# Routing tokens to experts group by group, with fixed regions of rows, in a vision tower with a mixture of experts

**Profile.** One profiled execution on the slowest core, in us unless ns is written; L12 is line 12 of the kernel. 1 busy time (PEld: TensorE's weight loads), 2 busy tenths in 40 slices (PEclk: granted clock), 3 DMA queues, 4 the chain that ended last, 5 costly groups with the idle time before them and its releaser, 6 DMA issues. The chain is left out here.

```text
span 1011.0 us, 20038 instructions
## 1 busy us (share of the span) xinstructions
PE 901.5 (89%) x5990; PEld 830.5 (82%) x5991; DVE 593.9 (59%) x1216; ACT 485.1 (48%) x997; POOL 325.4 (32%) x415
## 2 busy tenths in 40 slices
PE   5888999999999999986848899968999999999993
PEld 3667888788788878875747899968999999999993
DVE  3777678686767768674428777743444444444341
ACT  4554363544535463542233455524555555555551
POOL 3012130311213020221210577702444454544453
PEclk9998999999999999998769999978999999999997
DMA  8630030201103030200134477851333333333332
GB/s 282 274 105 1 1 111 0 93 16 39 70 0 109 0 109 0 78 16 17 32 123 144 155 228 232 263 172 25 52 48 56 49 47 51 47 51 55 47 47 23
DMA packets 56648, 82.57 MB, mean 82 GB/s; under 512 B 10411, under 2 KB 45836, under 8 KB 55564
## 3 DMA queue, kind: packets, MB, share of 16 engines
q1 hardware_dynamic: 41164, 63.46, 19.6%
q0 software_dynamic: 15456, 18.75, 10.7%
HBM read 55.58 MB, written 31.41 MB: 86 GB/s over the span
## 5 line engine op out<-in xcount | busy, mean ns | idle before, releaser
L1512 POOL DMA_INDIRECT out<-y_slot,tokens x78 | 126.6, 1623 | 101.8 <-ACT y_slot L1584 68.5
L1687 PE MATMUL psum<-w_sb,h_t 128*128 x936 | 158.4, 327 | 0.0
L1687 PEld LDWEIGHTS psum<-w_sb,h_t 128*128 128x128 f32 x936 | 151.2, 191 | 0.0
L114 PE MATMUL psum<-x_t_hi,ws_hi 128*128 128x256 f32 x330 | 102.4, 310 | 23.4 <-DVE hs_lo L1731 7.8
L114 PE MATMUL psum<-x_t_rest,ws_rest 97*128 97x256 f32 x330 | 95.9, 291 | 0.0
L114 PE MATMUL psum<-x_t_hi,ws_lo 128*128 128x256 f32 x330 | 95.7, 290 | 0.0
L114 PE MATMUL psum<-x_t_lo,ws_hi 128*128 128x256 f32 x330 | 95.6, 290 | 0.0
L114 PE MATMUL psum<-x_t_both,ws_both 128*128 128x256 f32 x330 | 95.5, 289 | 0.0
L114 PEld LDWEIGHTS psum<-x_t_hi,ws_hi 128*128 128x128 f32 x330 | 65.7, 199 | 25.5 <-issue 16.2
L399 POOL TENSOR_TENSOR coef<-coef,minus_half 128x4 f32<-128x4 f32 x8 | 8.2, 1021 | 242.3 <-DVE coef L1077 242.3
L1859 DVE TENSOR_SCALAR h_t<-psum 128x512 f32<-128x512 f32 x39 | 27.0, 692 | 85.2 <-PE psum L114 85.2
(11 more groups left out here) (260 smaller groups left out, 2478.1 us busy)
## 6 DMA issues: line engine op xcount, KB each, us to landing
w_sb<-patches SPq DMA_DIRECT2D x7, 1536.0 KB, 6.9
h_t<-w SPq DMA_DIRECT2D x24, 384.0 KB
slot_rows<-pad_rows SPq DMA_DIRECT2D x1, 7760.0 KB
routing<-slot_rows SPq DMA_DIRECT2D x40, 194.0 KB, 2.7
w_sb<-w POOLq DMA_DIRECT2D x8, 576.0 KB, 6.3
h_of_groups<-h SPq DMA_DIRECT2D x8, 384.0 KB, 2.5
w_sb<-x SPq DMA_DIRECT2D x8, 384.0 KB, 3.0
h_t<-h_of_groups SPq DMA_DIRECT2D x16, 192.0 KB, 3.7
```

What stands on the lines that cost most here:

```text
L114: m = pe.matmul(out, stationary[i], moving[i], start=(i == 0), stop=(i == 4))
L1512: pool.indirect_dma_start(out=d["out"], out_offset=bass.IndirectOffsetOnAxis(ap=tokens[:, j:j + 1], axis=0), in_=y_slot[:, j, 1, :], in_of ...
L1687: m = pe.matmul(psum[:, 5 + j, 0:EMB], h_t[:, par, c, P * j:P * j + P], w2[:, bass.ds(e, 1), c, :].rearrange("p a n -> p (a n)"), start=(c ...
```

**Starting point.**

| | us |
|---|---|
| median of 3 runs | 1009.15 (1007.72 to 1012.03) |
| span of the profiled execution | 1011.0 |
| TensorE busy in the span | 901.5 |
| VectorE busy | 593.9 |
| ScalarE busy | 485.1 |
| GpSimd busy | 325.4 |

**Task.**

```python
xf = x.reshape(-1, Dx)                       # 4096 x 192
logits = xf @ Wr.T                           # 8 experts
topv, idx = jax.lax.top_k(logits, K)         # K = 2
gate_k = jax.nn.softmax(topv, axis=-1)
gates = jnp.zeros((T, logits.shape[-1]), x.dtype).at[jnp.arange(T)[:, None], idx].add(gate_k)
h = jax.nn.relu(jnp.einsum('td,ehd->teh', xf, W1) + b1)     # 768 hidden
y = jnp.einsum('teh,edh->ted', h, W2) + b2
moe = jnp.einsum('te,ted->td', gates, y)
sh = jax.nn.relu(xf @ sW1.T + sb1) @ sW2.T + sb2
out = moe + 0.1 * K * sh
```

**Patch.** The routing moves into the front's pipeline: the pick of two experts, the ranks by two matmuls and the rows are computed for 512 tokens at a time (tiles of 128x32 instead of 128x256), two groups behind the group in work, and the last group's routing runs at the start of the shared stage. Each expert gets a fixed region of 4096 rows in DRAM, so that a token's row does not depend on the counts of later groups. GpSimd copies x3 twice (once for each choice), adds gate and token number, and scatters 8 times a group. The regions' pad rows (32768 rows instead of 10240) are written in 8 pieces. After the last group a table gives each slot its expert and the row at which it starts, and the loads of the slots read that row from the table. The loads of the second weights change their order and place.

```diff
-QUARTERS = 4
-QT = NT // QUARTERS
+REGION = T
+PIECE = REGION // G
...
-    d["slot_rows"] = nc.dram_tensor("slot_rows", [(SLOTS + 1) * SLOT, ROW], F32, kind="Internal").ap()
+    d["slot_rows"] = nc.dram_tensor("slot_rows", [NE * REGION + SLOT, ROW], F32, kind="Internal").ap()
...
+def pick(dve, link, r, iota, k):
+    link(dve.tensor_reduce(r.top[:, k, :], r.logits[:], AX.X, ALU.max))
+    link(dve.tensor_tensor(r.place[:], r.logits[:], by_expert(r.top[:, k, :]), ALU.is_lt))
+    link(dve.scalar_tensor_tensor(r.place[:], r.place[:], float(NE), by_token(iota), ALU.mult, ALU.add))
+    link(dve.tensor_reduce(r.at_expert[:], r.place[:], AX.X, ALU.min))
+    link(dve.tensor_tensor(r.chosen[:, k], by_token(iota), by_expert(r.at_expert[:]), ALU.is_equal))
+def pick_first(dve, link, r, iota):
+    pick(dve, link, r, iota, 0)
+    link(dve.scalar_tensor_tensor(r.logits[:], r.chosen[:, 0], -FAR, r.logits[:], ALU.mult, ALU.add))
+def pick_second(dve, link, r, iota, gap_ready, mask_ready):
+    pick(dve, link, r, iota, 1)
+    dve.tensor_tensor(r.gap[:], r.top[:, 1, :], r.top[:, 0, :], ALU.subtract).then_inc(gap_ready, 1)
+    dve.tensor_tensor(r.mask[:], r.chosen[:, 0], r.chosen[:, 1], ALU.add).then_inc(mask_ready, 1)
+def place_tokens(dve, link, r, ranks, totals, ranks_read):
+    for t in range(SUB):
+        link(dve.tensor_tensor(r.before[:, t + 1, :], r.before[:, t, :], totals[:, t, :], ALU.add))
+    dve.tensor_tensor(r.place[:], ranks, r.before[:, 0:SUB, :], ALU.add).then_inc(ranks_read, 1)
+def rows_and_gates(dve, link, r, ranks_read, n_read, rows_ready, gates_ready):
+    dve.wait_ge(ranks_read, n_read)
+    link(dve.tensor_tensor(r.by_k[:], r.chosen[:], r.place[:].unsqueeze(1).broadcast_to([P, TOPK, SUB, NE]), ALU.mult))
+    link(dve.tensor_reduce(r.rows_f[:], r.by_k[:], AX.X, ALU.add))
+    dve.tensor_copy(r.rows[:], r.rows_f[:]).then_inc(rows_ready, 1)
+    link(dve.tensor_copy(r.before[:, 0, :], r.before[:, SUB, :]))
+    link(dve.tensor_scalar(r.gap[:], r.gate[:, 2, :], 1.0, None, ALU.add))
+    link(dve.reciprocal(r.gate[:, 0, :], r.gap[:]))
+    dve.tensor_tensor(r.gate[:, 1, :], r.gate[:, 2, :], r.gate[:, 0, :], ALU.mult).then_inc(gates_ready, 1)
+LINKS = 6 + 5 + 4 + 5
+def count_ranks(pe, psum, r, tri, ones, done):
+    flat = r.mask[:].rearrange("p t e -> p (t e)")
+    pe.matmul(psum[:, 0:SUB * NE], tri, flat, start=True, stop=True)
+    pe.matmul(psum[:, SUB * NE:2 * SUB * NE], ones, flat, start=True, stop=True).then_inc(done, 1)
+def send_rows(pool, d, r, sent):
+    for k in range(TOPK):
+        for t in range(SUB):
+            pool.indirect_dma_start(out=d["slot_rows"], out_offset=bass.IndirectOffsetOnAxis(ap=r.rows[:, k, t:t + 1], axis=0),
+                                    in_=r.rows_of_x[:, k, t, :], in_offset=None).then_inc(sent, 16)
...
         def store_x3(g):
-            sp.wait_ge(x3_ready, SUB * g + SUB)
-            sp.dma_start(x3_all[:, bass.ds(SUB * g, SUB), 0:EMB], x3[:]).then_inc(x3_kept, 16)
             sp.wait_ge(x3_t_ready, 2 * g + 2)
             for j, n in ((0, P), (1, TAIL)):
                 sp.dma_start(d["x3t"][bass.ds(g, 1), 0:n, j, :].rearrange("a p t -> p (a t)"), x3_t[0:n, j, :]).then_inc(x3_t_kept, 16)
+        def fill_pads(g):
+            regions = d["slot_rows"][0:NE * REGION, :].rearrange("(e p) w -> e p w", p=REGION)
+            piece = regions[:, bass.ds(PIECE * g, PIECE), :].rearrange("e (a p) w -> a e (p w)", a=16)
+            pads = d["pad_rows"].rearrange("(a p) w -> a (p w)", a=16).unsqueeze(1).broadcast_to([16, NE, PIECE // 16 * ROW])
+            sp.wait_ge(pads_in, 16 * g + 16)
+            sp.dma_start(piece, pads).then_inc(pads_in, 16)
...
-        sp.dma_start(d["slot_rows"].rearrange("(s p) w -> s p w", p=SLOT),
-                     d["pad_rows"].unsqueeze(0).broadcast_to([SLOTS + 1, SLOT, ROW])).then_inc(pads_in, 16)
-        sp.dma_start(x3_all[:, :, EMB + 1:EMB + 2], d["token_ids"].unsqueeze(2),
-                     allow_slow_non_contiguous=True).then_inc(pads_in, 16)
+        sp.dma_start(d["slot_rows"][NE * REGION:, :].rearrange("(a p) w -> a (p w)", a=16),
+                     d["pad_rows"][0:SLOT, :].rearrange("(a p) w -> a (p w)", a=16)).then_inc(pads_in, 16)
+        fill_pads(0)
         load_patches(2)
         with sp.Fori(0, G - 3) as g:
             store_h2(g)
             load_patches(g + 3)
+            fill_pads(g + 1)
...
+        def copy_rows(g):
+            pool.wait_ge(x3_ready, SUB * g + SUB)
+            least(pool, sent, SENT * g)
+            apart(pool, pool_passed)
+            pool.tensor_copy(r.rows_of_x[:, :, :, 0:EMB], x3.unsqueeze(1).broadcast_to([P, TOPK, SUB, EMB])).then_inc(x_copied, 1)
+            ids = r.token_ids[:, bass.ds(SUB * g, SUB)].unsqueeze(1).broadcast_to([P, TOPK, SUB])
+            pool.tensor_copy(r.rows_of_x[:, :, :, EMB + 1], ids).then_inc(x_copied, 1)
+        def dispatch(g):
+            pool.wait_ge(rows_ready, g + 1)
+            pool.wait_ge(gates_ready, g + 1)
+            apart(pool, pool_passed)
+            pool.tensor_copy(r.rows_of_x[:, :, :, EMB], r.gate[:, 0:TOPK, :]).then_inc(x_copied, 1)
+            pool.wait_ge(x_copied, 3 * g + 3)
+            pool.wait_ge(pads_in, 16 * g + 32)
+            apart(pool, pool_passed)
+            send_rows(pool, d, r, sent)
         def both(g, more):
+            routed = not isinstance(g, int) or g > 1
+            if routed:
+                copy_rows(g - 2)
             add_b_gau(g - 1)
             coef1(g)
             coef2_of(g - 1)
             rope_second(g)
+            if routed:
+                dispatch(g - 2)
...
         def back(g):
+            copy_rows(g - 1)
             add_b_gau(g)
+            dispatch(g - 1)
             coef2_of(g)
+            pool.wait_ge(sent, SENT * (G - 1))
...
-            least(act, x3_kept, 16 * g)
+            least(act, x_copied, 3 * g - 1)
...
             att_t_out(g, 3)
+            if not isinstance(g, int) or g > 1:
+                gate_exp(g - 2)
...
+            if not isinstance(g, int) or g > 1:
+                rank(g - 2)
...
             probs_t_out(g, 3)
             silu(b, 8)
+            routed = not isinstance(g, int) or g > 1
             if more:
                 split_patches(g + 1, (2, 4))
             gate_out(b, 0)
             normalise(g, 3)
+            if routed:
+                route_first(g - 2)
             if more:
                 split_patches(g + 1, (4, 6))
             gate_out(b, 1)
             gate_out(b, 2)
+            if routed:
+                route_second(g - 2)
             for s in range(SUB):
                 moments1(g, s)
             moments1_end(g, 16 * g - 8)
             if more:
                 tok_lo_out(g + 1, 0)
+            if routed:
+                route_places(g - 2)
             if more:
                 tok_lo_out(g + 1, 1)
             xn_out(g)
...
+            if routed:
+                route_rows(g - 2)
...
-            for k in range(6, 9):
-                silu(g, k)
+            silu(g, 6)
+            route_first(g - 1)
+            silu(g, 7)
+            route_second(g - 1)
+            silu(g, 8)
+            route_places(g - 1)
+            route_rows(g - 1)
             for c in range(EC):
                 gate_out(g, c)
...
+            row = sp.value_load(slot_row[0:1, bass.ds(s, 1)], min_val=0, max_val=NE * REGION)
+            sp.dma_start(x_slot[:, par], d["slot_rows"][bass.ds(row, SLOT), :].rearrange("(j p) w -> p j w", p=P)).then_inc(x_slot_in[par], 16)
...
-        def dispatch(k, q):
-            for t in range(QT * q, QT * q + QT):
-                pool.indirect_dma_start(out=d["slot_rows"], out_offset=bass.IndirectOffsetOnAxis(ap=rows[:, k, t:t + 1], axis=0),
-                                        in_=x3_all[:, t, :], in_offset=None).then_inc(dispatched[q], 16)
-        behind = -(-NT * ROW // (HK * EMB))
-        freed = [min(QT * q * ROW // (HK * EMB), behind) for q in range(QUARTERS)] + [behind]
+        pool.tensor_copy(r.rows_of_x[:, :, :, 0:EMB], r.x3.unsqueeze(1).broadcast_to([P, TOPK, SUB, EMB])).then_inc(x_copied, 1)
+        ids = r.token_ids[:, NT - SUB:NT].unsqueeze(1).broadcast_to([P, TOPK, SUB])
+        pool.tensor_copy(r.rows_of_x[:, :, :, EMB + 1], ids).then_inc(x_copied, 1)
+        load_w2((2, 3, 4))
+        pool.wait_ge(rows_ready, 1)
+        pool.wait_ge(gates_ready, 1)
+        pool.tensor_copy(r.rows_of_x[:, :, :, EMB], r.gate[:, 0:TOPK, :]).then_inc(x_copied, 1)
+        pool.wait_ge(x_copied, 3)
+        send_rows(pool, d, r, sent)
         pool.wait_ge(shared_hi, 3)
         pool.wait_ge(shared_lo, 3)
-        load_w2(range(behind, NE))
-        pool.wait_ge(rows_ready, 1)
-        pool.wait_ge(gates_ready, 1)
-        pool.tensor_copy(x3_all[:, :, EMB], gate[:, 0, :]).then_inc(gate_set, 1)
-        pool.wait_ge(gate_set, 1)
-        for q in range(QUARTERS + 2):
-            if q < QUARTERS:
-                dispatch(0, q)
-            if 0 <= q - 1 < QUARTERS:
```

(141 more changed lines are left out.)

86 lines of the change are left out of this document (55 added, 31 removed).

**Outcome.** Slower: a run takes 0.85% more time than it did.

| | before | after |
|---|---|---|
| median, us | 1009.69 (1002.53 to 1012.03, 8 runs) | 1016.9 (1014.43 to 1019.5, 8 runs) |
| span of the profiled execution, us | 1011.0 | 1014.4 |

The changed kernel is slower: ratio of all runs 1.0085, 95% interval 1.0061 to 1.0109 (the medians alone differ by 7.2 us, 0.7%). The trace shown of the kernel before is of an execution near the longest of its times, so the spans differ by only 3.4 us.

A forecast was written before the change was run, and what follows sets the result against it. TensorE was taken to bound the front and the shared expert. The terms +7 +4 -5 +1 -5 +1 -1 gave +2, rounded up to +3 us: predicted 1012 us, range 998 to 1026.

The forecast's parts named there:

- TensorE bounds the front and the shared expert: Front and shared expert: TensorE sets the time; the change acts on VectorE and GpSimd beside it, and on transfers around the handover.
- VectorE's added operations: Front: about 25 small VectorE operations per group, 1 us a group for six groups, with two more matmuls each: +6 to +8 us.
- The routing in the drain: Last group's drain in the front: a chain of dependences with the routing standing before the gating: +4 us.
- Taking the routing out of the shared expert: Shared expert: about 20 VectorE operations on 128x256 and the running sums leave: -4 us, and -1 for the clock.
- The expert weights loaded at once: Start of the shared expert's scope: loading the experts' weights at once may cost +1 us.
- The earlier second weights: Handover to the slots: TensorE's waits stand behind late loads of second weights; those loads go earlier: -5 us.
- the larger table: Handover: the slot table grows by about 4 us of VectorE, most hidden in TensorE's waits: +1 us.
- Pads, 0 to -1 us: Regions' pads are written in pieces in quiet DMA time: 0 to -1 us.
- The strongest way to a faster kernel: Front: VectorE's slack takes the routing whole and only the drain pays: 1001 us; chance of faster 0.34.

**Why the prediction was right in direction and wrong in most of its terms.**

The prediction said slower by 3 us, 998 to 1026, with a chance of 0.41 for slower; the kernel takes 1016.9 us against 1009.69. Its direction and range hold, the loss is more than twice the one forecast, and most of its terms were mis-sized.

**The cause.** Routing in the front's last stretch, between the second-norm statistics of the last two groups, costs about 7 us: it takes 39.5 us in the changed kernel (41.1 and 40.7 in two kernels that differ from it only in later parts), 33.8 and 32.4 in two traces of the kernel before, and 32.6 with the routing and the scatter of the seventh group left out, which makes the whole kernel 9.5 us faster. The loads of second weights, issued five together, cost 6 to 7 us in the shared stage (131.3 us against 124.5 with the loads one by one). Against both stands what the shared stage gains from the routing it no longer does: 8.1 us in the three half groups in which VectorE routed (33.2 us before, 25.0 in the changed kernel), 5.5 and 7.2 in two kernels with the loads one by one. With both costs taken away (the one by leaving the seventh group's routing out) the kernel is 0.8% faster than the one before; with both in it, 0.85% slower. The 0.8% is no gain that this design reaches as it stands, since that kernel leaves out work that the result needs.

**TensorE bounds the front and the shared expert.** Right. It works 902 of 1014 us, the same work as before.

**VectorE's added operations cost 1 us a group, with the matmuls 6 to 8 us in all.** Right in sign, three to five times too large. The operations are there at the size read (0.19 us each), but from the first norm of group 1 to the second norm of group 5 the kernel takes 303.6 us against 303.0, and the next group 53.9 against 53.1: 1.4 us in all in this trace, 2.2 in that of the kernel with the weight loads one by one. The error was to price a chain by its length where the trace before showed VectorE with 12.9 us of idle time in 50. That the pieces fall into this idle time is a reading of the traces, not a test.

**The routing in the drain costs 4 us.** The mechanism was right and the size was off: the stretch loses 5.7 to 7.1 us. The window from which the term was read (455 to 470 us, TensorE busy 9.4 of 15) lies ahead of this stretch, in which TensorE works 25.7 of 33.8 us in the kernel before. The chain itself costs 3.8 us in the changed kernel's trace (5.1 us from the last silu to the gating, 1.3 before), and 5.5 and 5.3 in two kernels with the same front, where VectorE also waits 1.6 and 1.4 us for the sixth group's scatter to land. So the chain came near the 4 us in part by luck: 2.4 of its 3.8 us are two small VectorE operations that last until a GpSimd operation beside them ends, a row copy beside the one and an addition beside the other, though the prediction took GpSimd's row copies to be hidden. In the kernel that gates first the same two operations have no GpSimd operation beside them and take 0.22 and 0.17 us. And TensorE, left nearly idle, does the gated unit's matmuls at a granted clock of 0.50 (1.2 GHz) instead of 1.00 (2.4 GHz), 2.4 us more. The Trainium skill, in "GPSIMD Engine Reference", section "1. Specifications", says that GpSimd's SBUF interfaces are shared with VectorE, with contention for VectorE instructions in a 2-port mode or with two SBUF inputs. By that rule, the trace agrees for the multiplication, which has two such inputs: it took 1.24 us instead of 0.23, while in the kernel that gates first the gatings, with one input in PSUM, kept their 0.69 us beside the same GpSimd operations. The cast, 1.55 us instead of 0.17, has one input, and no run shows its mode.

**Taking the routing out of the shared expert gives 4 us of TensorE's idle time, and 1 for the clock.** Too small, and hidden by the loads. With the loads one by one the stage is 8.4 to 8.8 us shorter than before (6.3 to 6.7 in the kernel that also leaves out the seventh group's routing). VectorE's work falls by 8.5 us, near the 9 counted. TensorE's idle time falls from 13.8 to 9.4 us, near the 4 us predicted. What was mis-sized is the other part: its busy time falls by 4.4 us too, with a mean granted clock of 0.96 instead of 0.94 and narrower ranking matmuls, where 1 us was counted. These figures hold the move of the weight loads as well; no run takes the routing out alone.

**The expert weights loaded at once may cost 1 us.** This is the step that failed most. It looked only at the three loads at the stage's start, and for these it was near: the first half group took 9.6 us, and 8.4 with the loads moved. The five loads behind the last scatter were not counted. They put 2.9 MB in front of a load of 192 KB that VectorE needs next; it was used 8.6 us after its issue, 3.0 us in the kernel before, and that half group took 15.1 us, and 9.1 with the loads moved. Loading one expert for each half group made the kernel 6.2 us faster. The loads come from GpSimd and h2 from SyncE; the Trainium skill, "DMA: Bandwidth & Descriptors", section "Issuing engines are not separate DMA queues", says that all of them run on the same 16 DMA engines and interleave. By that rule, the trace agrees: the DMA engines were busy 0.97 of the time from 570 to 580 us.

**The earlier second weights give 5 us at the handover, the larger table takes 1.** The first half was right in size: with the table moved to an earlier gap the handover takes 28.6 us, against 32.8 and 35.1 before. The second was not: the table stands right in front of TensorE's next input, so its 4.8 us (1.1 before) cost 4.4 us, and the handover stayed at 33.0. With the table moved alone the kernel took 1011.7 us.

**Pads, 0 to -1 us.** Nothing can be seen of them. The start of the changed kernel took 120.4 us against 118.3 and 116.2, but four kernels that are the same in that part had 117.4 to 120.1 us, and writing the first piece later gave 120.1.

**The strongest way to a faster kernel: VectorE's slack takes the front's routing whole, only the drain pays, 1001 us.** Its premise came nearly true (1.4 to 2.2 us in the steady front instead of 7), and the kernel was slower all the same, by the drain, the five loads and the table. The 1001 us do not follow from the prediction's own terms either: they come to 1004 without the 7.

That direction and range held is in part luck. Errors of opposite sign cancelled: too much cost in the steady front and too little gain in the shared stage, against too little cost in the drain, for the weight loads and for the table.

**What to carry to other kernels.**

Work moved into a pipeline that has slack was nearly free here in its steady part and dear at its end, where a chain of dependences has nothing beside it: price the two apart, and count what the idle does to the clock of the matmuls behind it. When a wait that used to space out large transfers is removed, look at which small load they will now stand in front of. A table that is needed late should be computed in a gap, not at the last place before its use.

**What the runs showed of the hardware.**

- A VectorE operation of 0.17 us took 1.55 us while a GpSimd operation on other tiles ran, and ended within 0.02 us of it (GpSimd 504.99 to 506.78 us, VectorE 505.25 to 506.80). The same was seen a microsecond earlier in that kernel. In the kernel with the weight loads one by one it was the cast (1.10 us instead of 0.17) and an operation on 128x4 (1.81 instead of 0.17). With the gating put first, the gatings (one input in PSUM) kept their 0.69 us beside the same GpSimd operations, and the cast without one took 0.17. In the kernel before, an addition of 1.23 us took 2.88 us beside a GpSimd addition of 1.83 us and ended 1.1 us after it. No run changes this alone.
- Two traces of one kernel, 1011.0 and 1004.4 us, agree within 0.1 us over 303 us of steady groups; 5.7 of the 6.6 us between them stand in the start, the last stretch of the front and the change to the slots.
